# A state-space stage with its state taken over delta*x: four states by 32 channels in a tile, exponents summed on TensorE's four row strips

## The chip, the core and the metric

The kernel runs on one core of one Trainium2 chip. The metric is the device time of the whole program in microseconds (us). TensorE is written PE, VectorE DVE, ScalarE ACT, GpSimd POOL, and SyncE SP. Each engine works through its own list of instructions in order, and waits on semaphores that the others count up.

## What is computed

The program is a chain of six blocks (a state-space block, a convolution block, two graph blocks, a slice attention, two mixtures of experts). The change touches the first alone: twelve layers, for 8 images of 1024 tokens and 64 channels. One layer, cut to what matters:

```python
xn = layer_norm(x);  xp = xn @ proj + b;  z = silu(xp)
u0 = softplus(xp @ convf + b);  u1 = softplus(reversed(xp) @ convb + b)    # two directions
def ssm(x):                                   # x is u0, or u1 and then turned back
    delta, B, C = split(x @ dbc);  delta = softplus(delta @ dtp + b)
    h[t] = exp(delta[t] * A) * h[t-1] + delta[t] * B[t] * x[t]    # 64 channels x 16 states
    y[t] = sum over the 16 states of h[t] * C[t];  return y + x * D
out = ssm(u0) * z + ssm(u1) * z + x
```

`A` is -exp(A_log), of one value for each channel and state; `B` and `C` have one value for each token and state, the same for all channels.

## The kernel before

The stage is one function, `ssm_stage`, with a list of instructions for each engine, written out by hand. Two images make one pair, so that their 2 x 64 channels fill the 128 partitions. One *turn* is one layer of one pair: 12 layers by 4 pairs are 48 turns, and in a loop over turns the lists repeat. A turn has 32 *steps* (2 directions by 16 states, step `k`), each on tiles of 128 partitions by 1024 tokens:

- PE spreads row n of B over the channels, into one of two tiles `B_ps` (`copies`, L302, bfloat16), after the scan two steps ago has been done with it.
- DVE multiplies `B_ps` by `dx` (that is delta times x) in place (`input_part`, L616).
- ACT makes `dA = exp(delta * A)` straight from `delta`, with the column of A as its scale (`decay`, L455), into one of four tiles, up to three steps ahead.
- DVE runs the recurrence as one scan over 1024 tokens (`scan`, L630), backwards in time for the second direction.
- POOL multiplies the states by row n of C, which the DMA has spread over the channels (`output_part`, L535).
- PE adds that product into `y_ps` with an identity matrix, three steps later (`add_y`, L308).

Steps 5, 13, 21 and 29 (`ASIDE`) get their B row from the DMA; POOL multiplies it by `dx` (L541), and ACT writes the decay into `B_ps` (L460). Around these steps lie the *jobs* of the next turn (norm, projections, softplus, the splitting of B into three bfloat16 parts): PE makes one in the tile `pp`, ACT reads it, a step or more later comes the next (`prepare_next` and `prepare_backward`, each keyed by `k`). At the end of a turn DVE multiplies `y_ps` by z (`gate`, L636), and POOL adds to x.

The lines that set DVE's order, and ACT's:

```python
V.tensor_tensor(B_ps[k % 2][:, :], dx[dir_of(k)[0]][:, :], B_ps[k % 2][:, :], ALU.mult).then_inc(dbu_ready, 1)
V.tensor_tensor_scan(hst[k % DEEP][:, ::step], decayed[:, ::step], driven[:, ::step], 0.0, ALU.mult, ALU.add)
A(dA[k % DEEP][:, :], delta[d][:, :], ACT.Exp, scale=negA[:, n:n + 1]).then_inc(decay_ready, 1)
```

Of the kernel before, what the change touches and what calls it, by code (L numbers as in the profile page):

```python
# [51 lines left out]
def ssm_stage(nc, x_in, params, consts, selectors, c_rows, x_sb):  # L52

# [12 lines left out]

    pe_s = Steps("xc var fold xp cf cb dt0 BC0 rest0 low0 dt1 BC1 rest1 D0 low1 D1")
    act_s = Steps("xc sq lnv rstd fold A_exp D A_neg xn xp cf_abs cf_relu cf_exp cf_ln cb_abs cb_relu cb_exp cb_ln "
                  "dt_abs0 dt_relu0 dt_exp0 dt_ln0 C_copy0 B_hi0 B_mid0 B_parts0 "
                  "dt_abs1 dt_relu1 dt_exp1 dt_ln1 C_copy1 B_hi1 z B_mid1 B_parts1")
# [8 lines left out]

    pool_s = Steps("xhat u0 u1 delta0 dx0 delta1 dx1")

    with ExitStack() as ctx:
# [17 lines left out]
        relu, soft = some("relu", [P, L]), some("soft", [P, L])
        start = sb("start", [P, 12])

        u, delta, dx = some("u", [P, L]), some("delta", [P, L]), some("dx", [P, L])
        Bpart = [sb(f"Bpart_{d}", [96, L], bf16) for d in range(2)]
# [3313 lines left out]
```

## Time and profile before

| | |
|---|---|
| median of 3 runs | 10161.0 us (10157.07 to 10163.91) |
| the profiled execution, first to last instruction | 10143.9 us, with a mean granted PE clock of 0.912 of full speed |
| the state-space stage in it | from 562 us to 5963 us: 48 turns |
| busy in the stage's steady part | PE 84%, DVE 95%, ACT 63%, POOL 92% |

The profile has no time of its own for the profiled execution other than this span; the median of the runs is 17.1 us above it, which is what lies around the span. A busy share is the time in which an instruction of the engine was under way; the granted clock is what share of its full rate of 2.4 GHz the PE was given.

### The profile page before, as it was taken

The page shows a single profiled execution, that of the slowest core. Times are in us where ns is not written, and L with a number is a line of the kernel's source. Part 1 is how long each engine was busy: PE and PEld are TensorE (multiplying, and loading weights), DVE is VectorE, ACT ScalarE, POOL GpSimd, SP SyncE. Part 2 cuts the span into 40 slices and gives each one's busy share as a digit, 9 for nine tenths or more (in the row PEclk, how much of TensorE's full clock was granted, in tenths as well). Part 3 has the DMA queues.
Part 4 walks back from the last instruction along what each step waited for, and adds up shares of the span by engine and source line. Part 5 has one row for each costly group of instructions (what it writes and reads, how often), then busy time and mean ns, then how long its engine had stood idle before and what let it go on. Part 6 is the DMA issues. An engine that isn't in the chain of part 4 may idle for free. (4 is left out here: it accounts for less than half of the span.)

```text
span 10143.9 us, 112154 instructions
## 1 busy us (share of the span) xinstructions
PE 8072.4 (80%) x34375; PEld 3940.3 (39%) x34375; DVE 7637.6 (75%) x6811; ACT 5145.0 (51%) x6135; POOL 6836.4 (67%) x3865
## 2 busy tenths in 40 slices
PE   0158888888888888888888879799969999984769
PEld 0123333333333333333333333233347777763522
DVE  8769999999999999999999963377735555544144
ACT  0046666666666666666666633277725544431123
POOL 0059999999999999999999973400047777763047
PEclk9679999999999999999999989699969999985579
DMA  0056666666666666666666650000022222210022
GB/s 10 0 135 180 179 177 176 181 175 180 180 175 177 177 183 176 179 180 177 178 177 183 176 115 1 11 1 1 1 32 27 29 27 27 27 23 6 0 72 89
DMA packets 386408, 1065.36 MB, mean 105 GB/s; under 512 B 106626, under 2 KB 130050, under 8 KB 383890
## 3 DMA queue, kind: packets, MB, share of 16 engines
q1 hardware_dynamic: 338994, 1044.56, 39.1%
q0 software_dynamic: 47136, 17.04, 3.7%
q8 instruction: 181, 2.97, 0.1%
q14 instruction: 97, 0.79, 0.0%
HBM read 996.37 MB, written 63.50 MB: 104 GB/s over the span
## 5 line engine op out<-in xcount | busy, mean ns | idle before, releaser
L535 POOL TENSOR_TENSOR hC<-h,Cb 128x1024 f32<-128x1024 f32 x1536 | 3603.7, 2360 | 431.6 <-DVE h L630 399.4
L630 DVE TENSOR_TENSOR_SCAN h<-dA,B_ps 128x1024 f32<-128x1024 f32 x1344 | 3073.4, 2287 | 156.3
L308 PE MATMUL y_ps<-hC,con 128*128 128x512 f32 x6144 | 2969.4, 606 | 80.7 <-DVE gz L636 80.3
L455 ACT ACTIVATE dA<-delta,negA 128x1024 f32<-128x1024 f32 x1344 | 1537.3, 1146 | 1199.8 <-DVE h L630 1199.1
L616 DVE TENSOR_TENSOR B_ps<-dx,B_ps 128x1024 f32<-128x1024 f32 x1344 | 1623.5, 1208 | 167.1 <-PE B_ps L302 167.1
L308 PEld LDWEIGHTS y_ps<-hC,con 128*128 128x128 f32 x6144 | 1185.5, 194 | 1143.9 <-issue 940.8
L2696 POOL DMA_INDIRECT g_got<-scratch_node,g_idx x1152 | 1147.6, 996 | 359.9 <-issue 350.8
L302 PE MATMUL B_ps<-Bpart,sel 96*128 96x512 bf16 x2688 | 827.1, 390 | 648.0 <-DVE h L630 645.9
L2746 PE MATMUL g_pick<-g_third,g_hot 128*128 128x256 bf16 x10752 | 1262.2, 274 | 0.0
L2746 PEld LDWEIGHTS g_pick<-g_third,g_hot 128*128 128x128 bf16 x10752 | 1020.7, 98 | 204.5 <-issue 81.4
L2792 ACT ACTIVATE g_hot<-g_fill 128x512 bf16<-128x512 f32 x896 | 486.0, 594 | 650.1 <-PE g_fill L2729 649.2
L302 PEld LDWEIGHTS B_ps<-Bpart,sel 96*128 96x128 bf16 x2688 | 209.7, 99 | 1526.3 <-DVE h L630 1233.9
L2857 DVE COPY_PREDICATED g_pick<-g_bits,g_pick 128x512 f32<-128x512 int32 (+3 forms) x896 | 368.8, 412 | 536.8 <-PE g_pick L2746 508.6
L2541 POOL DMA_INDIRECT scratch_place<-r_adst,start_idx x64 | 63.1, 985 | 905.7 <-DVE r_adst L2576 886.4
L1387 ACT ACTIVATE g_both<-g_ab 128x1024 f32<-128x1024 f32 x512 | 497.2, 1023 | 207.8 <-PE g_ab L1309 207.3
L1309 PE MATMUL g_ab<-g_query,g_key 32*128 32x512 f32 x2048 | 492.5, 627 | 9.5 <-ACT g_both L1387 9.1
L1445 DVE TENSOR_REDUCE g_mrow<-g_top 128x1 f32<-128x1024 f32 x256 | 313.6, 1225 | 232.4 <-PE g_top L1337 223.3
L541 POOL TENSOR_TENSOR drive<-dx,drive 128x1024 f32<-128x1024 f32 x192 | 453.5, 2362 | 1.0 <-DMA drive<-scratch_c_rows 1.0
L630 DVE TENSOR_TENSOR_SCAN h<-B_ps,drive 128x1024 f32<-128x1024 f32 x192 | 434.9, 2265 | 0.0
L368 ACT ACTIVATE soft<-pp,par 128x1024 f32<-128x1024 f32 x192 | 213.1, 1110 | 412.3 <-PE pp L207 412.3
L2172 PE MATMUL o_ps<-o_con,o_key 128*128 128x128 f32 x224 | 50.3, 417 | 451.4 <-DVE o_key L2225 370.0
L592 POOL MEMSET start<- 128x1 f32 x1 | 0.1, 99 | 574.2 <-DMA soft<-in_selectors 574.2
(500 smaller groups left out, 11608.9 us busy)
## 6 DMA issues: line engine op xcount, KB each, us to landing
Cb<-scratch_c_rows SPq DMA_DIRECT2D x3072, 256.0 KB, 4.0
drive<-scratch_c_rows SPq DMA_DIRECT2D x384, 256.0 KB, 5.2
eb_share<-scratch_gate_rows SPq DMA_DIRECT2D x128, 256.0 KB, 3.5
scratch_c_rows<-BCrow SPq DMA_DIRECT2D x96, 256.0 KB, 4.0
scratch_edge<-g_out SPq DMA_DIRECT2D x64, 384.0 KB, 2.3
par<-in_ssm SPq DMA_DIRECT2D x48, 395.5 KB, 5.0
g_got<-scratch_node,g_idx POOLq DMA_INDIRECT x1152
scratch_place<-s_zero SPq DMA_DIRECT2D x4, 1024.0 KB, 10.4
```

What stands on the lines that cost most here:

```text
L302: last = nc.tensor.matmul(B_ps[k % 2][:, hs], sel[:, n, :], Bpart[d][:, hs], start=True, stop=True)
L308: last = nc.tensor.matmul(y_ps[:, hs], con[:, K_ID:K_ID + P], hC[k % DEEP][:, hs], start=(k == 0), stop=(k == STEPS - 1))
L455: A(dA[k % DEEP][:, :], delta[d][:, :], ACT.Exp, scale=negA[:, n:n + 1]).then_inc(decay_ready, 1)
L535: G.tensor_tensor(hC[k % DEEP][:, :], hst[k % DEEP][:, :], Cb[k % DEEP][:, :], ALU.mult).then_inc(prod_ready, 1)
L541: G.tensor_tensor(drive[:, :], dx[dir_of(k)[0]][:, :], drive[:, :], ALU.mult).then_inc(aside_dbu, 1)
L616: V.tensor_tensor(B_ps[k % 2][:, :], dx[dir_of(k)[0]][:, :], B_ps[k % 2][:, :], ALU.mult).then_inc(dbu_ready, 1)
L630: V.tensor_tensor_scan(hst[k % DEEP][:, ::step], decayed[:, ::step], driven[:, ::step], 0.0, ALU.mult, ALU.add).then_inc(scanned, 1)
L1309: last = M(pair_ps[h][:, halves[branch]], key[p % 3][rows, j * P:(j + 1) * P], query[p % 3][rows, halves[half]], start=True, stop=True)
L1387: A(both[g % 2][:, h, :, :].rearrange("p a t -> p (a t)"), pair_ps[h][:, :], ACT.Exp).then_inc(exped, 1)
L2696: nc.gpsimd.indirect_dma_start(out=got[g][:, j, :], out_offset=None, in_=node_tbl, in_offset=Off(ap=idx[b % 2][:, at + j:at + j + 1], axis ...
L2746: last = nc.tensor.matmul(to, ones[:, q, v, k, :], third[part][:, v * RESTS:(v + 1) * RESTS, :].rearrange("p r f -> p (r f)"), start=(v == ...
L2792: A(hot[unit_no(c, u) % 2][:, q, half * 2:half * 2 + 2, :, :].rearrange("p v k e -> p (v k e)"), full("match", (c, u), half, q)[:, :], ACT ...
```

## The change

The whole stage is written anew. The recurrence is divided by `dx`: with g = h / dx it reads g[t] = exp(delta[t] * A + log dx[t-1] - log dx[t]) * g[t-1] + B[t], and the sum over states of g * C is multiplied by `dx` once, at the end. So

- a tile holds 4 states by 32 channels. A *unit* (32 in a turn, `k`) is one direction, one half of the 1024 tokens, four states and one image; its tile is 128 by 1024 as before, the two halves of its columns being the two halves of the channels. Two units (both images) are a *couple*, `c`.
- `B_ps` is spread once for both halves, 128 by 512 (`inputs`, L304), and DVE's multiplication by `dx` is gone. DVE runs two scans over 512 tokens for a unit (L691); those of the second half of the tokens start from the last state of the first half.
- The exponent is now a sum over two matmuls: rates times `delta`, and `q` (the difference of the logarithms) times a stacking matrix. For a couple that is 8 matmuls in fp32 with 32 rows each, on PE's four row strips, into the four banks of `ring` (`exponents`, L286 and L289). ACT makes `dA` from `ring` (`decay`, L428).
- POOL multiplies by C for 26 of the 32 units, DVE for six (`ASIDE` = 3, 6, 15, 17, 20, 24, L699). PE sums the four states of a tile by a matmul with 32 columns, four of them side by side for a couple (`add_y`, L313), two couples late (`LATE = 2`).
- `pp` is half as wide (512 tokens), so each job comes in two halves, one in nearly every unit. `q` and its logarithms are new work for ACT and POOL, four products of `y_ps` with `dx` (L710) for DVE.

The core of the new lists (`jobs` stands for the tables `front` and `back`, keyed by unit):

```diff
-ASIDE = (5, 13, 21, 29)
-DEEP = 4
-PE_SHIFT, SHIFT, LATE = 3, 4, 3
+DECAYS, STATES, OUTS, ROWS = 4, 8, 4, 4
+LATE = 2
+ASIDE = (3, 6, 15, 17, 20, 24)
+front = {1: "rest1_0", 3: "rest1_1", 22: "rest0_0", 24: "rest0_1"}
+back = {0: "BC1_0", 1: "low1_0", 2: "BC1_1", 3: "low1_1", 4: "xc_0", 5: "xc_1", 6: "comb0",
+        7: "var_0", 8: "var_1", 9: "fold", 10: "sk_0", 11: "sk_1", 12: "xp_0", 13: "xp_1",
+        14: "cf_0", 15: "cf_1", 16: "cb_0", 17: "cb_1", 19: "dt0_0", 20: "dt0_1",
+        21: "BC0_0", 22: "low0_0", 23: "BC0_1", 24: "low0_1", 25: "dt1_0", 26: "dt1_1", 30: "comb1"}
...
-    def copies(k):
-        d, n = dir_of(k)
-        for hs in halves:
-            last = nc.tensor.matmul(B_ps[k % 2][:, hs], sel[:, n, :], Bpart[d][:, hs], start=True, stop=True)
-        last.then_inc(b_ready, 1)
-    def add_y(k):
-        for hs in halves:
-            last = nc.tensor.matmul(y_ps[:, hs], con[:, K_ID:K_ID + P], hC[k % DEEP][:, hs],
-                                    start=(k == 0), stop=(k == STEPS - 1))
-        last.then_inc(y_added, 1)
+    def unit(k):
+        d, hh, jq, b = k // NST, k // GROUP % 2, k % GROUP // 2, k % 2
+        return d, hh if d == 0 else 1 - hh, jq, b
...
+    def exponents(t, c, opened=False):
+        if c >= COUPLES:
+            t, c = t + 1, c - COUPLES
+        d, half, jq, _ = unit(2 * c)
+        ge(pe, e_read, t * UNITS + 2 * c)
+        if c == 0:
+            pe.wait_ge(pool_ahead, pool_a.after("q0", t))
+            pe.wait_ge(act_ahead, act_a.after("rates", t))
+        elif c == COUPLES // 2:
+            pe.wait_ge(pool_ahead, pool_a.after("delta1", t))
+            pe.wait_ge(pool_early, pool_e.after("q1", t))
+        for s in range(4):
+            M(ring[s // 2][:, halves[s % 2]], rates[strip(s), jq * P:(jq + 1) * P], delta[d][strip(s), halves[half]],
+              start=True, stop=False)
+        for s in range(4):
+            made = M(ring[s // 2][:, halves[s % 2]], stack[strip(s), :], q[d][strip(s), halves[half]],
+                     start=False, stop=True)
+            if s % 2 == 1:
+                made.then_inc(e_made, 1)
+    def inputs(t, k, last):
+        if k >= UNITS:
+            t, k = t + 1, k - UNITS
+        d, half, jq, b = unit(k)
+        if k == 0:
+            pe.wait_ge(job_read, serial(t - 1, "low0_1"))
+        elif k == NST:
+            pe.wait_ge(job_read, serial(t, "low1_1", last))
+        ge(pe, scanned, t * SCANS + 2 * (k - 2) + 2)
+        M(B_ps[k % 2][:, :], sel[:, 2 * jq + b, :], Bpart[d][:, halves[half]], start=True, stop=True).then_inc(b_made, 1)
+    def add_y(t, c):
+        if c % 4 == 0:
+            ge(pe, y_taken, t * GROUPS + c // 4)
+        for k in (2 * c, 2 * c + 1):
+            after_product(pe, t, k)
+        for s in range(4):
+            added = M(y_ps[strip(s), :], stack[:, 0:STRIP], hC[(2 * c + s // 2) % OUTS][:, halves[s % 2]],
+                      start=c % 4 == 0, stop=c % 4 == 3)
+        added.then_inc(y_added, 1)
...
+    def turn(t, first, last):
+        for k in range(UNITS):
+            c = k // 2
+            job(t, front.get(k), first, last)
+            if not (last and k + 1 >= UNITS):
+                inputs(t, k + 1, last)
+            if k % 2 == 0:
+                if c >= LATE:
+                    add_y(t, c - LATE)
+                elif not first:
+                    add_y(t - 1, c - LATE + COUPLES)
+            elif not (last and c + 2 >= COUPLES):
+                exponents(t, c + 2)
+            job(t, back.get(k), first, last)
...
-    def decay(k):
-        d, n = dir_of(k)
-        A(dA[k % DEEP][:, :], delta[d][:, :], ACT.Exp, scale=negA[:, n:n + 1]).then_inc(decay_ready, 1)
+    def decay(t, k):
+        if k >= UNITS:
+            t, k = t + 1, k - UNITS
+        act.wait_ge(e_made, t * UNITS + k + 1)
+        ge(act, scanned, t * SCANS + 2 * (k - DECAYS) + 2)
+        A(dA[k % DECAYS][:, :], ring[k % 2][:, :], ACT.Exp, scale=-1.0).then_inc(e_read, 1)
+    def argument(name, k, bias):
+        hs = in_half(name)
+        A(soft[k][:, hs], pp[:, :], ACT.Abs, bias=vec(bias))
+        A(relu[k][:, hs], pp[:, :], ACT.Relu, bias=vec(bias)).then_inc(job_read, 1)
...
+    def between(t, k):
+        if k == 8:
+            act.wait_ge(job_read, serial(t - 1, "var_1"))
+            A(rstd[:, :], rstd[:, :], ACT.Exp, scale=-0.5).then_inc(act_ahead, 1)
+        elif k == 11:
+            act.wait_ge(pool_ahead, pool_a.after("xhat", t))
+            A(xn[:, :], xn[:, :], ACT.Identity, bias=vec(V_LB), scale=vec(V_G)).then_inc(act_ahead, 1)
+        elif k == 12:
+            A(w_d[:, :], ident, ACT.Copy, scale=vec(V_D)).then_inc(act_ahead, 1)
+        elif k == 15:
+            logarithm(t, "cf", 0)
+        elif k == 17:
...
+    def turn(t, first, last):
+        for k in range(UNITS):
+            job(t, front.get(k), last)
+            if not (last and k + 2 >= UNITS):
+                decay(t, k + 2)
+            job(t, back.get(k), last)
+            early(t, k, first, last)
+            if not last:
+                between(t + 1, k)
...
-    def input_part(t, k):
-        dve.wait_ge(b_ready, inside((t, k)) + 1)
-        V.tensor_tensor(B_ps[k % 2][:, :], dx[dir_of(k)[0]][:, :], B_ps[k % 2][:, :], ALU.mult).then_inc(dbu_ready, 1)
+    def scan(t, k):
+        d = unit(k)[0]
+        step, end = ((1, HALF - 1), (-1, 0))[d]
+        dve.wait_ge(b_made, t * UNITS + k + 1)
+        dve.wait_ge(e_read, t * UNITS + k + 1)
+        after_product(dve, t, k - STATES)
+        for dh in range(2):
+            out = hst[k % STATES][:, halves[dh]]
+            begin = 0.0 if k // GROUP % 2 == 0 else out[:, end:end + 1]
+            V.tensor_tensor_scan(out[:, ::step], dA[k % DECAYS][:, halves[dh]][:, ::step],
+                                 B_ps[k % 2][:, ::step], begin, ALU.mult, ALU.add).then_inc(scanned, 1)
+    def output_aside(t, k):
+        dve.wait_ge(scanned, t * SCANS + 2 * k + 2)
+        dve.wait_ge(c_here[k // 2 % ROWS], t * (64 * COUPLES // ROWS) + 64 * (k // 2 // ROWS + 1))
+        ge(dve, y_added, t * COUPLES + (k - OUTS) // 2 + 1)
+        V.tensor_tensor(in_two(hC[k % OUTS]), in_two(hst[k % STATES]), spread(k), ALU.mult).then_inc(aside_ready, 1)
```

What this does to the order of the instructions. First PE, around two projections of a turn (of both listings the opening's turn, where no register arithmetic stands between). Before, from the second half of the backward convolution's job on: `pp` is a job, `B_ps` a spread row of B, `y_ps` an addition of a product `hC`.

```order
L302 MATMUL B_ps0<-Bpart_1,sel 128x512
L308 MATMUL y_ps<-hC_0,con 128x512 [waits prod_ready]
L308 MATMUL y_ps<-hC_0,con 128x512
...
L207 MATMUL pp<-xp,par 128x512 [waits act_done]
L207 MATMUL pp<-xp,par 128x512
L308 MATMUL y_ps<-hC_1,con 128x512 [waits prod_ready]
L308 MATMUL y_ps<-hC_1,con 128x512
```

PE after the change, the same projections, in units 14 to 17:

```order
L267 MATMUL pp<-xp,par 128x512 [waits job_read]
L304 MATMUL B_ps1<-Bpart_1,sel 128x512 [waits scanned]
L313 MATMUL y_ps<-hC_0,stk 32x512 [waits prod_ready]
L313 MATMUL y_ps<-hC_0,stk 32x512
L313 MATMUL y_ps<-hC_1,stk 32x512 x2
L267 MATMUL pp<-xp,par 128x512 [waits job_read]
L304 MATMUL B_ps0<-Bpart_1,sel 128x512 [waits scanned]
L286 MATMUL ring0<-delta_1,rates 128x512 [waits e_read]
L286 MATMUL ring0<-delta_1,rates 128x512
L286 MATMUL ring1<-delta_1,rates 128x512 x2
L289 MATMUL ring0<-q_1,stk 128x512 x2
L289 MATMUL ring1<-q_1,stk 128x512 x2
```

Between two jobs there now stands, by turns, an addition of four matmuls and a group of eight for the exponents, and the group has a wait of its own, for ACT to have read `ring` (`e_read`).

ACT at the same place. Before, its decays come from `delta` and wait for scans alone:

```order
L368 ACTIVATE soft_0<-pp,par 128x1024 [waits pe_done]
L369 ACTIVATE relu_0<-pp,par 128x1024
L476 REGISTER_ALU
L455 ACTIVATE dA_2<-delta_1,negA 128x1024 [waits scanned]
```

After, `sq`, `xc`, `soft_1` and `relu_1` are what it makes of a job, and `dA` what it makes of `ring`:

```order
L428 ACTIVATE dA_0<-ring0 128x1024 [waits scanned,e_made]
L433 ACTIVATE sq<-pp,par 128x512 [waits job_made]
L434 ACTIVATE xc<-pp,par 128x512
L428 ACTIVATE dA_1<-ring1 128x1024 [waits scanned,e_made]
L433 ACTIVATE sq<-pp,par 128x512 [waits job_made]
L434 ACTIVATE xc<-pp,par 128x512
L439 ACTIVATE sq<-sq 128x1024 [waits job_read]
L441 ACTIVATE sq<-sq,con 128x1024 [waits act_ahead]
L428 ACTIVATE dA_2<-ring0 128x1024 [waits scanned,e_made]
```

Every decay now stands behind the reading of a job that PE has to make first, and waits for PE itself (`e_made`).

DVE, where a scan is listed as SCALAR_TENSOR_TENSOR. Before, a product and a scan for each step:

```order
L616 TENSOR_TENSOR B_ps1<-dx_1,B_ps1 128x1024 [waits b_ready]
L629 REGISTER_ALU [waits decay_ready,dbu_ready]
L630 SCALAR_TENSOR_TENSOR h_3<-dA_3,B_ps1 128x1024 [waits prod_ready]
```

After, two scans of half the length for each unit:

```order
L195 REGISTER_ALU [waits e_read,b_made]
L691 SCALAR_TENSOR_TENSOR h_5<-dA_1,h_5,B_ps1 128x512 [waits prod_ready]
L691 SCALAR_TENSOR_TENSOR h_5<-dA_1,h_5,B_ps1 128x512
L685 REGISTER_ALU
```

The product has left DVE's list.

## Rows read from the trace of the kernel before

**Rows 1.** Stretches of the stage: length, busy time of each engine, granted clock, DMA

```profile
core 0: us, PE busy (x) PEld busy (x) DVE busy (x) ACT busy (x) POOL busy (x), PEclk, DMA share, GB/s
1300.00:2300.00 1000.00, 841.39 (x2137) 349.51 (x2136) 946.00 (x549) 631.79 (x629) 920.28 (x405) 0.97 0.68 178
```

**Rows 2.** The turn's last product on DVE, L636, all its instructions

```profile
L636 DVE TENSOR_TENSOR gz<-z,y_ps x48: 1211/1211/1222, 745.7 to 5959.4; 128x1024 f32<-128x1024 f32 x48
```

**Rows 3.** Costliest groups of the page: count, busy us, mean ns, idle before

```profile
L535 POOL TENSOR_TENSOR hC<-h,Cb 128x1024 f32<-128x1024 f32 x1536 | 3603.7, 2360 | 431.6 <-DVE h L630 399.4
L630 DVE TENSOR_TENSOR_SCAN h<-dA,B_ps 128x1024 f32<-128x1024 f32 x1344 | 3073.4, 2287 | 156.3
L616 DVE TENSOR_TENSOR B_ps<-dx,B_ps 128x1024 f32<-128x1024 f32 x1344 | 1623.5, 1208 | 167.1 <-PE B_ps L302 167.1
```

**Rows 4.** Timeline of the stage: start us, length us, instructions, idle before

```profile
2999.92 1.21 DVE L616 TENSOR_TENSOR B_ps<-dx,B_ps 128x1024 f32<-128x1024 f32 x1
3000.06 0.61 PE L302 MATMUL B_ps<-Bpart,sel 96*128 96x512 bf16 x2 [0.54 <-DVE h L630]
3000.50 1.88 PE L308 MATMUL y_ps<-hC,con 128*128 128x512 f32 x4
3001.25 2.29 DVE L630 TENSOR_TENSOR_SCAN h<-dA,B_ps 128x1024 f32<-128x1024 f32 x1
3003.45 1.21 DVE L616 TENSOR_TENSOR B_ps<-dx,B_ps 128x1024 f32<-128x1024 f32 x1
```

**Rows 5.** Timeline of the graph attention: matmuls on strips of PE

```profile
6801.64 1.06 PE L1323 MATMUL g_sum<-g_E,g_val 128*32 128x512 f32 x8
6802.64 0.70 PE L1337 MATMUL g_top<-g_plain,g_key 32*128 32x512 f32 x2
6802.65 0.70 PE L1309 MATMUL g_ab<-g_query,g_key 32*128 32x512 f32 x2
6803.17 0.59 PE L1337 MATMUL g_top<-g_plain,g_key 32*128 32x512 f32 x2
6803.18 1.44 PE L1309 MATMUL g_ab<-g_query,g_key 32*128 32x512 f32 x6
6804.55 1.12 PE L1355 MATMUL g_side<-g_tnT,g_ws 64*128 64x512 f32 x2
6805.60 0.70 PE L1337 MATMUL g_top<-g_plain,g_key 32*128 32x512 f32 x2
```

**Rows 6.** Timeline of the stage's opening: from PE to ACT and back

```profile
575.07 3.78 PE L295 MATMUL pp<-x_sb,con 128*128 128x512 f32 x4 [73.37 <-DMA soft<-in_selectors]
578.95 1.02 ACT L413 ACTIVATE xc<-pp 128x1024 f32<-128x1024 f32 x1 [1.27 <-PE pp L295]
579.87 1.02 ACT L414 ACTIVATE sq<-pp 128x1024 f32<-128x1024 f32 x1
580.94 0.50 PEld L207 LDWEIGHTS pp<-sq,con 128*128 128x128 f32 x2 [3.67 <-ACT sq L414]
```

**Rows 7.** ACT's groups by form: count, busy us, mean ns, idle before

```profile
L1387 ACT ACTIVATE g_both<-g_ab 128x1024 f32<-128x1024 f32 x512 | 497.2, 1023 | 207.8 <-PE g_ab L1309 207.3 <-DVE g_E L1438 0.5
L1410 ACT ACTIVATE g_key<-g_side,g_con 128x512 f32<-128x512 f32 x32 | 22.0, 688 | 48.2 <-PE g_side L1355 48.2
L374 ACT ACTIVATE soft<-soft 128x1024 f32<-128x1024 f32 x192 | 200.9, 1046 | 0.0
L376 ACT ACTIVATE soft<-soft,con 128x1024 f32<-128x1024 f32 x192 | 220.9, 1150 | 6.3
L401 ACT ACT_TABLE_LOAD x48 | 61.6, 1283 | 0.9
```

**Rows 8.** DVE's scans and 512-column products elsewhere, by form

```profile
L2905 DVE TENSOR_TENSOR_SCAN g_O<-g_R,g_X 128x660 f32<-128x660 f32 x64 | 98.0, 1531 | 2.2
L2885 DVE TENSOR_TENSOR_SCAN g_m<-g_penx,g_e 128x132 f32<-128x132 f32 x64 | 28.3, 442 | 2.2
L1812 DVE TENSOR_TENSOR eb_hid<-eb_silu,eb_ps 128x512 f32<-128x512 f32 x256 | 176.2, 688 | 230.2 <-ACT eb_silu L1792 230.2
```

**Rows 9.** Stretches of other stages, same columns as Rows 1

```profile
6571.00:7369.00 798.00, 728.44 (x4550) 268.65 (x4550) 598.72 (x567) 568.17 (x661) 0.00 (x0) 0.98 0.01 1
7400.00:7570.00 170.00, 121.14 (x480) 79.01 (x480) 49.38 (x67) 30.24 (x43) 85.17 (x81) 0.53 0.41 45
9380.00:9640.00 260.00, 186.93 (x908) 150.89 (x908) 45.79 (x150) 36.79 (x72) 0.00 (x0) 0.57 0.00 0
```

More of the change, by code:

```diff
@@ L101, in ssm_stage @@
+        rates = sb("rates", [P, QUADS * P])
         w_dt, w_d = sb("w_dt", [P, P]), sb("w_d", [P, P])
-        xc, sq, xp, z, gz = (sb(n, [P, L]) for n in ("xc", "sq", "xp", "z", "gz"))
+        xc, sq, xp = (sb(n, [P, L]) for n in ("xc", "sq", "xp"))
         xn, rstd = xc, sq
[L104 to L108, printed above, removed]
@@ L345, in _, with job @@
-                for k in range(STEPS - LATE, STEPS):
-                    pe.wait_ge(prod_ready, (TURNS - 1) * STEPS + k + 1)
-                    add_y(k)
+                    elif name[:3] == "dt1":
+                        pe.wait_ge(pool_ahead, pool_a.after("u1", t))
+                        product(w_dt[:, :], u[1][:, in_half(name)])
+                def job(t, name, first, last):
+                    if name is None:
+                        return
+                    if name in opening:
+                        if not last:
+                            ahead(t + 1, name)
+                    elif not (first and name == "comb0"):
+                        own(t, name, last)
@@ new lines, in _ @@
+                pe.wait_ge(loaded, 64)
+                pe.wait_ge(sel_set, 3)
+                for name in opening:
+                    ahead(0, name)
+                for c in range(2):
+                    exponents(0, c)
+                inputs(0, 0, False)
+                turn(0, True, False)
+                with pe.Fori(1, TURNS - 1) as it:
+                    turn(it, False, False)
+                turn(TURNS - 1, False, True)
+                for c in range(COUPLES - LATE, COUPLES):
+                    add_y(TURNS - 1, c)
@@ L508, in _ @@
+                for k in range(UNITS):
+                    for jobs in (front, back):
+                        if jobs.get(k) in opening:
+                            ahead(0, jobs[k])
+                    between(0, k)
+                for k in range(2):
+                    decay(0, k)
+                turn(0, True, False)
+                with act.Fori(1, TURNS - 1) as it:
+                    turn(it, False, False)
+                turn(TURNS - 1, False, True)
             @block.gpsimd
@@ L607, in _ @@
+                turn(TURNS - 1, False, True)
+                pool.wait_ge(job_read, serial(TURNS - 1, "comb1", True) + 1)
                 update(TURNS - 1)
```

819 lines of the change are left out of this document (389 added, 430 removed).

## The prediction

> **What bounds the kernel now.** I read the busy shares of the stage first. In its steady part DVE is at work 946 of 1000 us, POOL 920, PE 841 and ACT 632, with PE's clock granted at 0.97 of full [rows 1]. A turn's last product is at 745.7 us the first time and at 5959.4 us the 48th, so a turn takes 5213.7 / 47 = 110.9 us [rows 2]. The cost groups say what DVE does in it: 28 products of 1.21 us and 32 scans of 2.29 us [rows 3]. In the timeline a scan is followed by its next product after 2.20 us, and a product by the scan that needs it after 1.33 us [rows 4]: 3.53 us a step, or 28 x 3.53 + 4 x 2.2 + 1.2 = 109 us a turn. DVE is the bound. POOL has 44 operations of 2.36 us, 104 us. ACT and PE only wait for scans.
>
> **The change, engine by engine.** DVE loses the 28 products. A scan over 512 tokens isn't in the trace; scans of 132 and 660 columns take 0.44 and 1.53 us and the one of 1024 2.29 [rows 3, 8], so I take 1.22, and 1.13 from start to start (the 1024 one starts its successor 0.09 us before its end). A scan that begins from a stored state could cost more; the bounds are 1.10 (half of 2.20) and 1.53, the longer neighbour. 64 x 1.13 = 72.5 us, with six products of 1.21 us and six of 512 columns at 0.69 [rows 8] 84 us. POOL has 26 products with C and 10 others: 36 x 2.36 = 85 us; its products now read C with a repeated half, which no row shows, and for which I take the 2.36 of all its products, the lower bound (the upper is twice that, were the two halves two operations: 4.72). Both engines would be done in 85 to 90 us, some 20 less than now. If they set the pace this would be a large gain.
>
> They don't, I think, because PE and ACT now wait for each other in a ring. The diff has four facts. (1) `exponents(t, c + 2)`, at an odd unit 2c+1, waits until ACT has read both tiles of the couple before, that is for `decay` of unit 2c+3. (2) ACT does that decay at unit 2c+1, behind its reading of the job of unit 2c. (3) PE makes the job of unit 2c after `inputs` and `add_y` of that unit, and those after the exponents and the job of unit 2c-1. (4) Both lists are in order, and `ring` takes four of PE's eight banks, so there is one couple of it. So from one group of exponents to the next goes a closed chain:
>
> 1. The exponents: 8 fp32 matmuls, two passes each, four strips at once, so four rounds. The graph attention has four rounds on row strips: they start at 6802.64, the second 0.53 later, and the next group starts at 6804.55 [rows 5]: 1.91 us, with the change of tiling behind it.
> 2. The job of the odd unit, one fp32 matmul of 512 columns: 6804.55 to 6805.60, 1.05 us [rows 5].
> 3. `inputs`, one bfloat16 matmul: two take 0.44 us to the start of the next [rows 4]; one, with about 0.08 for the change of tiling, 0.30.
> 4. `add_y`, four fp32 matmuls on column strips, eight passes: 6801.64 to 6802.64, 1.00 us [rows 5].
> 5. The job of the even unit until ACT can start: 1.12 us recorded [rows 5] and 0.10 until ACT starts (578.85 to 578.95) [rows 6]: 1.22.
> 6. ACT reads it, twice (absolute value, relu): 0.688 us each on 512 columns [rows 7], starts 0.10 before the end of the one before as in [rows 6]: 2 x 0.585 = 1.17.
> 7. The decay, an exponential from PE's memory; the nearest is 1.023 us [rows 7], and PE starts 0.05 after an end of ACT's (580.89 to 580.94) [rows 6]: 1.07.
>
> The sum is 1.91 + 1.05 + 0.30 + 1.00 + 1.22 + 1.17 + 1.07 = 7.72 us a couple, and 16 couples are 123.5 us, where DVE has 84 us of work. Two steps take 6.9 us today.
>
> To this comes ACT's other work, between a job's reading and the next decay. At even units (8, 12, 20, 26) it delays the decay in full: the exponential of the variance 0.96, a copy of 0.3, two logarithm pairs of 1.08 + 1.05 (starts of 1.046 and 1.150 us operations [rows 7]): 5.5 us. At odd units (7, 9, 11, 15, 17, 25) stand a logarithm of 1.05, two table loads of 1.28 [rows 7] with the Silu 3.5, 1.15, two pairs 4.3, 1.05: 11.0 us. There PE is busy too, with items 3 to 5, 2.52 us, against 2.26 of ACT's own, so only 0.26 of each is covered: 9.4 us remain. Off go units without a job or with one read only once: 29 (3.0), 31 (1.6) and 18 (2.2) without a job, three single reads 1.8, and 1.1 net of the two-matmul jobs and `comb0`, which DVE reads: 7.5 us. 123.5 + 5.5 + 9.4 - 7.5 = 131 us. I take 130 at full clock, as a few of the odd units' operations will overlap POOL's waits.
>
> The clock: items 1 to 5 are PE's, 5.48 of 7.72. With 0.97 as now, 16 x 5.48 = 88 us grow by 2.7. PE will pause some 1.6 us in each couple, more than now, so I allow a little below that: 133 us a turn.
>
> The wait for the decay is new, and behind it on PE stand the job, the next `inputs` and `add_y`. DVE waits for `inputs`: it will show some 40 us a turn of waiting for `B_ps`, POOL as much. The DMA moves half the bytes (tiles of 32 partitions, not 64); its 0.68 share [rows 1] wasn't a bound, so that gives nothing. Adding two couples late is also hidden: the products of a couple are ready 2 units (some 8 us) before PE comes to them. If DVE were the bound, POOL's lag would count there.
>
> In total (133 - 110.9) x 48 = 1061 us. The opening and the last turn differ by some 10 us, which I leave out. On the profiled span of 10143.9 us that is 11205; the runs' median lies 17 us above the span, so 11220.
>
> **A rule against the strips.** [rows 5] has four passes, two of L1337 and two of L1309, starting within 0.01 us, and the next ones 0.53 and then 0.43 us on, as for single passes of plain matmuls (four in 1.88 us, [rows 4]). So four strips cost one pass, but the first round 0.10 more. The Trainium skill (TensorE: Matmul & The Clock Gate, section Measured speedup vs the span model) puts four row tiles at 3.07 times, not four. By it a round is 0.56 us, an estimate, and the sum is some 6.7 us a turn more, 11540.
>
> **Rivals.**
> - *The clock falls.* PE at 71 to 72% busy was granted 0.53 and 0.57 in two stretches of other stages, and at 91% 0.98 [rows 9]; half level is 1.2 GHz. After the change PE is busy about 65 to 75%. For: those rows. Against: at half clock PE's work nearly doubles and fills the pauses, and its pauses are short. At a mean of 0.80 the 88 us grow by 22: 150 us a turn less some overlap, 145, or 11800; at 0.90, 11450. Chance 0.15 for a mean below 0.88.
> - *Each round on strips costs like the first one*, 0.53 us: 0.31 a couple for the exponents and 0.1 for the addition, 6.5 us a turn, 11530. For: changes of tiling stand at every group here. Chance 0.08. The Trainium skill's figure above (TensorE: Matmul & The Clock Gate) would come to about the same.
> - *The strips don't overlap at all.* 16 passes of 0.43 are 6.9 us, 5 more a couple, 80 a turn: 15000. Against: [rows 5] has the same shapes, in distinct banks. Chance 0.04.
> - *A cheaper ring.* The starts and changes of tiling (0.10 and 0.09, some four a couple) lie behind other matmuls: 0.6 us less a couple, 123 us a turn, 10740. Chance 0.10.
> - *No ring: DVE and POOL set the turn.* This ends on the other side. Every engine's own work is under 90 us (PE about 85, ACT 69), and were ACT's decays never behind a job the turn would be 90 us and the time 9160. It decides from 6.9 us a couple down; for a gain 0.8 us must leave the chain, and all of its operations but the decay are in the trace at their price. Chance 0.07.
>
> The forecast as such has 0.56. The chances from these: slower 0.92, no change 0.01, faster 0.07, where 0.2% (20 us) is about what a measurement of this kernel can tell from none. The range from 10800 to 12000 leaves out the gain, the serial strips, and parts of the falling clock and of the cheaper ring, together 0.2.
>
> **What the new profile would show.** The ring: a turn of 130 to 135 us; PE idle before L286, released by ACT's `dA`, some 30 to 40 us a turn; ACT idle before its readings of `pp`, released by PE, 40 us; DVE under 70% busy and waiting for `B_ps`. The parts: scans of 512 at 1.22 us, eight matmuls of exponents in 1.9 us, decays at 1.02 us. The granted clock says which of the rivals it is. I am wrong if DVE is over 90% busy and no wait of PE's for ACT shows, if POOL's products are well above 2.36 us (POOL would then be bound from 3.6 us on), or if the strips run one by one.

## The result: 16% slower, inside the range, beyond the likeliest case

| | median us | runs | ratio to before |
|---|---|---|---|
| before | 10159.0 | 4 (10146.7 to 10163.9) | |
| after | 11805.9 | 4 (11798.1 to 11824.6) | 1.1626 [1.1609, 1.1642] |

The forecast was 11220 us with a range of 10800 to 12000. The sign and the cause (a ring between PE and ACT) held; the likeliest time was 586 us too low, and what happened is the first rival, the falling clock, on top of the ring.

The steady part of the stage comes first, as in [rows 1]; columns are the window, the busy time of PE, of PE's weight loads, DVE, ACT and POOL, the granted clock, the DMA share and GB/s. Then the first scans of a turn tell the period: I call a turn from here on the distance from the first scan of one turn to that of the next, (7504.6 - 653.3) / 47 = 145.8 us, where [rows 2] gave 110.9. The first instruction of the next stage (a MEMSET on POOL, L803 before and L880 after) starts at 5963.5 us before and at 7614.8 us after the change. So the stage ends 1651 us later: 34.9 x 48 = 1675, less what its first and last turn give back. The medians differ by 1647 us: the difference lies in this stage.

```profile
core 0: us, PE busy (x) PEld busy (x) DVE busy (x) ACT busy (x) POOL busy (x), PEclk, DMA share, GB/s
2500.00:3500.00 1000.00, 716.73 (x3319) 213.39 (x3319) 637.64 (x524) 500.70 (x634) 594.88 (x248) 0.87 0.23 65
3500.00:4500.00 1000.00, 717.08 (x3311) 213.79 (x3311) 639.72 (x523) 497.11 (x630) 598.29 (x249) 0.86 0.23 64
```

Every engine is less busy than before: DVE 64% where it was 95%, POOL 60% for 92%, PE 72% for 84%, and the granted clock is 0.87 for 0.97. Nothing is full, so waits set the pace. The largest of them in 3000 us, which are 20.6 turns (who waited, for whom, us in total, times, the longest):

```profile
engine line waited for: us in total, times, longest us
DVE h L691 <- PE B_ps L304: 927.1, 378, 9.8
PEld ring L286 <- ACT dA L428: 807.3, 247, 5.7
PE ring L286 <- ACT dA L428: 698.8, 267, 4.9
POOL hC L602 <- PE y_ps L313: 354.6, 97, 6.5
...
ACT rows L448 <- PE pp L267: 231.1, 84, 6.0
ACT dA L428 <- PE ring L289: 217.7, 63, 4.3
...
ACT sq L433 <- PE pp L267: 197.2, 81, 5.6
```

PE waits 698.8 / 20.6 = 34 us a turn for ACT's `dA`, DVE 45 us for PE's `B_ps`, ACT for PE's ring and jobs: each waits for the next one. The costly groups of the page, those that answer to [rows 3] and the ones that are new:

```profile
L602 POOL TENSOR_TENSOR hC<-h,Cb 128x1024 f32<-128x1024 f32 x1248 | 3091.0, 2499 | 907.6 <-PE y_ps L313 842.0
L691 DVE TENSOR_TENSOR_SCAN h<-dA,B_ps 128x512 f32<-128x512 f32 x1536 | 1782.4, 1206 | 1532.1 <-PE B_ps L304 1372.1
L691 DVE TENSOR_TENSOR_SCAN h<-dA,h,B_ps 128x512 f32<-128x512 f32 x1536 | 1864.0, 1262 | 939.6 <-PE B_ps L304 867.2
L286 PE MATMUL ring<-delta,rates 32*128 32x512 f32 x6144 | 1128.4, 810 | 1658.6 <-ACT dA L428 1612.7
L428 ACT ACTIVATE dA<-ring 128x1024 f32<-128x1024 f32 x1536 | 1540.1, 1017 | 528.8 <-PE ring L289 528.2
...
L289 PE MATMUL ring<-q,stk 32*128 32x512 f32 x6144 | 1155.6, 831 | 0.0
...
L313 PE MATMUL y_ps<-hC,stk 128*32 128x512 f32 x6144 | 837.0, 617 | 11.9 <-DVE hC L699 10.4
...
L699 DVE TENSOR_TENSOR hC<-h,Cb 128x1024 f32<-128x1024 f32 x288 | 682.1, 2368 | 0.0
L304 PE MATMUL B_ps<-Bpart,sel 96*128 96x512 bf16 x1536 | 616.4, 401 | 5.6 <-DVE h L691 5.5
```

The scans of 512 tokens take 1.21 us, and 1.26 us if they start from a stored state (forecast 1.22), the decays 1.02 (1.02). VectorE's six products take 2.37 us, not 1.21. Of the two halves of the exponents, L286 has a mean of 810 ns and L289 831, and that is where the missing time is, as a piece of the timeline shows. One couple's way round the ring, and the exponents behind it (start, duration, and in brackets the idle time ahead and who ended it):

```profile
3015.24 1.14 PE L286 MATMUL ring<-delta,rates 32*128 32x512 f32 x8
...
3016.20 1.04 PE L289 MATMUL ring<-q,stk 32*128 32x512 f32 x8
...
3017.17 1.13 PE L267 MATMUL pp<-sq,con 128*128 128x512 f32 x2
...
3018.13 0.38 PE L304 MATMUL B_ps<-Bpart,sel 96*128 96x512 bf16 x1
...
3018.44 1.06 PE L313 MATMUL y_ps<-hC,stk 128*32 128x512 f32 x8
...
3018.92 1.14 ACT L444 ACTIVATE lr<-dx,stk 128x1024 f32<-128x1024 f32 x1
...
3019.44 1.13 PE L267 MATMUL pp<-sq,con 128*128 128x512 f32 x2
...
3019.96 1.01 ACT L428 ACTIVATE dA<-ring 128x1024 f32<-128x1024 f32 x1
...
3020.86 0.69 ACT L483 ACTIVATE sq<-pp,con 128x512 f32<-128x512 f32 x1
...
3021.58 1.06 ACT L517 ACTIVATE sq<-sq 128x1024 f32<-128x1024 f32 x1
...
3022.54 1.01 ACT L428 ACTIVATE dA<-ring 128x1024 f32<-128x1024 f32 x1
...
3023.60 2.09 PE L286 MATMUL ring<-delta,rates 32*128 32x512 f32 x8 [2.82 <-ACT dA L428]
...
3025.47 1.79 PE L289 MATMUL ring<-q,stk 32*128 32x512 f32 x8
...
3027.19 0.48 PE L351 MATMUL pp<-par 64*128 64x128 f32 x2
```

The exponents start at 3015.24 and the odd unit's job at 3017.17: 1.93 us for four rounds (forecast 1.91). Job to input 0.96 (1.05), input to addition 0.31 (0.30), addition to the even unit's job 1.00 (1.00). ScalarE comes to that job only at 3020.86, 1.42 us after its start, since a logarithm of its own (L444) and the decay before stand ahead; it reads the job, makes the exponential of the variance (3021.58, the 0.96 us that the forecast had for unit 8) and at last the decay that PE waits for. It ends at 3023.55, PE starts at 3023.60: the ring closes after 8.36 us, and PE has paused for 2.82 of them. By the prediction's prices this couple costs 7.72 us, 0.96 for the exponential, some 0.2 for what PE's items don't cover of the logarithm, less 0.59 because ScalarE reads the job once and not twice: 8.3 us. The ring is as forecast.

But the exponents behind the pause last from 3023.60 to the next job at 3027.19: 3.59 us, not 1.93. The granted clock in the pause and in the group:

```profile
3020.80:3023.60 2.80, 0.00 (x0) 0.00 (x1) 2.80 (x3) 2.72 (x4) 2.80 (x2) 1.00 0.61 165
3023.60:3027.00 3.40, 3.40 (x16) 1.22 (x16) 1.87 (x2) 0.00 (x0) 3.40 (x2) 0.50 0.00 0
```

PE did nothing for 2.80 us at a granted clock of 1.00 and was then busy throughout at 0.50, the lower level of 1.2 GHz. In the window of 3000 us there are 330 groups of exponents: 144 took less than 2.1 us (mean 1.93) and 186 more (mean 3.30). Their mean is 2.70 us. Ahead of the stretched groups PE had paused for 3.05 us in the mean, ahead of the others for 1.01.

### The profile page after: what moved, and what is told of

It reads as the page before. It is cut to its first block and busy times, and to the rows that moved or that the text cites. A ratio compares the mean times of both kernels' runs of the same rounds, so it can differ in the third digit from the quotient of the medians.

```text
span 11822.7 us, 141133 instructions
## 1 busy us (share of the span) xinstructions
PE 8617.3 (73%) x46087; PEld 3576.5 (30%) x46087; DVE 7039.5 (60%) x7530; ACT 5255.3 (44%) x7189; POOL 6073.4 (51%) x3431
## 3 DMA queue, kind: packets, MB, share of 16 engines
q1 hardware_dynamic: 211538, 540.50, 16.5%
## 5 line engine op out<-in xcount | busy, mean ns | idle before, releaser
L602 POOL TENSOR_TENSOR hC<-h,Cb 128x1024 f32<-128x1024 f32 x1248 | 3091.0, 2499 | 907.6 <-PE y_ps L313 842.0
L691 DVE TENSOR_TENSOR_SCAN h<-dA,B_ps 128x512 f32<-128x512 f32 x1536 | 1782.4, 1206 | 1532.1 <-PE B_ps L304 1372.1
L691 DVE TENSOR_TENSOR_SCAN h<-dA,h,B_ps 128x512 f32<-128x512 f32 x1536 | 1864.0, 1262 | 939.6 <-PE B_ps L304 867.2
L286 PE MATMUL ring<-delta,rates 32*128 32x512 f32 x6144 | 1128.4, 810 | 1658.6 <-ACT dA L428 1612.7
L428 ACT ACTIVATE dA<-ring 128x1024 f32<-128x1024 f32 x1536 | 1540.1, 1017 | 528.8 <-PE ring L289 528.2
L289 PE MATMUL ring<-q,stk 32*128 32x512 f32 x6144 | 1155.6, 831 | 0.0
L286 PEld LDWEIGHTS ring<-delta,rates 32*128 32x128 f32 x6144 | 279.5, 213 | 2110.3 <-ACT dA L428 1867.5
L313 PE MATMUL y_ps<-hC,stk 128*32 128x512 f32 x6144 | 837.0, 617 | 11.9 <-DVE hC L699 10.4
L699 DVE TENSOR_TENSOR hC<-h,Cb 128x1024 f32<-128x1024 f32 x288 | 682.1, 2368 | 0.0
L304 PE MATMUL B_ps<-Bpart,sel 96*128 96x512 bf16 x1536 | 616.4, 401 | 5.6 <-DVE h L691 5.5
L289 PEld LDWEIGHTS ring<-q,stk 32*128 32x128 f32 x6144 | 416.8, 247 | 495.0 <-issue 495.0
L1414 PE MATMUL g_top<-g_plain,g_key 32*128 32x512 f32 x1024 | 313.1, 689 | 71.1 <-DVE g_mrow L1522 69.3
```

The lines of the kernel that those rows point to most:

```text
L286: M(ring[s // 2][:, halves[s % 2]], rates[strip(s), jq * P:(jq + 1) * P], delta[d][strip(s), halves[half]], start=True, stop=False)
L289: made = M(ring[s // 2][:, halves[s % 2]], stack[strip(s), :], q[d][strip(s), halves[half]], start=False, stop=True)
L304: M(B_ps[k % 2][:, :], sel[:, 2 * jq + b, :], Bpart[d][:, halves[half]], start=True, stop=True).then_inc(b_made, 1)
L313: added = M(y_ps[strip(s), :], stack[:, 0:STRIP], hC[(2 * c + s // 2) % OUTS][:, halves[s % 2]], start=c % 4 == 0, stop=c % 4 == 3)
L428: A(dA[k % DECAYS][:, :], ring[k % 2][:, :], ACT.Exp, scale=-1.0).then_inc(e_read, 1)
L602: G.tensor_tensor(in_two(hC[k % OUTS]), in_two(hst[k % STATES]), spread(k), ALU.mult).then_inc(prod_ready, 1)
```

## The experiments

Ten kernels, timed in 3 or 5 rounds each against the kernel before on the same chip. The theory (ring): exponents, job, inputs, addition, job, ScalarE's reading and decay form a closed chain, and what is above its 130 us a turn is exponents issued at half clock behind the chain's own pauses. The rivals: the clock alone makes the kernel slow; the products of VectorE and GpSimd slow each other and set the pace; or PE's work as such does.

**Ring, from ScalarE's side.** The decays of a couple both stand ahead of the reading:

```diff
 job(t, front.get(k), last)
-if not (last and k + 2 >= UNITS):
+if k % 2 == 0 and not (last and k + 2 >= UNITS):
     decay(t, k + 2)
+    decay(t, k + 3)
 job(t, back.get(k), last)
```

> ScalarE's list alone is changed: both decays of a couple stand at the even unit, ahead of its reading of that unit's job, where the changed kernel has one of them behind that reading. Nothing is added or taken away. Ring theory (TensorE's exponents and ScalarE's reading and decay follow each other in a closed chain, 7.7 us a couple at full clock): ScalarE's reading (1.17 us) leaves the chain and the additions and jobs of TensorE lie beside the decays, so a turn falls from 145.9 us to 112 to 120 us, the kernel from 11806 us to 10200 to 10600, and TensorE's idle time in front of the exponents from 34 us a turn to under 10. Clock theory (the changed kernel is slow mainly because TensorE is granted 0.86): the order of decays takes little away, 11600 or more. Theory of the products (VectorE and GpSimd slow each other and set the pace): no change, 11750 to 11850.

Measured: 10567.6 us, ratio 1.041 [1.0392, 1.0427], a turn 121.1 us at a granted clock of 0.93.

```profile
DVE h L692 <- PE B_ps L304: 408.5, 359, 3.6
PE ring L286 <- ACT dA L428: 335.0, 224, 3.9
```

Three quarters of the whole loss are gone by an exchange of two instructions in ScalarE's list: (11806 - 10568) / (11806 - 10159) = 0.75. PE's wait for `dA` fell from 34 to 335.0 / 24.8 = 13.5 us a turn (3000 us are 24.8 of its turns), not under 10, and the turn lies just above the 112 to 120 us expected.

**Ring or PE's work.** Twice the same 0.86 us of work a couple: inside the ring (the first four exponents twice), and in the pause ahead of the wait (the input matmul five times). Then, with the same edit, nine times:

```diff
 # first kernel, in exponents(t, c)
+for s in range(4):
+    M(ring[s // 2][:, halves[s % 2]], rates[...], delta[d][...], start=True, stop=True)
 for s in range(4):
     M(ring[s // 2][:, halves[s % 2]], rates[...], delta[d][...], start=True, stop=False)
...
 # second kernel, in inputs(t, k, last); third kernel: range(8 ...)
+for _ in range(4 if k % 2 == 0 else 0):
+    M(B_ps[k % 2][:, :], sel[:, 2 * jq + b, :], Bpart[d][:, halves[half]], start=True, stop=True)
 M(B_ps[k % 2][:, :], sel[:, 2 * jq + b, :], Bpart[d][:, halves[half]], start=True, stop=True).then_inc(b_made, 1)
```

> Each group of exponents gets its first four matmuls twice, the same operands into the same places, so TensorE has two rounds more per couple, 2 x 0.43 us at full clock, inside the suspected ring. Ring theory: all of it counts, 16 x 0.86 = 13.8 us a turn at full clock and 16 at the granted 0.86, times 48: 12450 to 12600 us. Clock theory: TensorE is busier and is granted more, so part comes back, 12100 to 12400. Theory of the products: TensorE has pauses in each couple that take in 0.86 us, 11800 to 11900.

> The same amount of work for TensorE as in the run that doubles four matmuls of the exponents, but in its pause: at odd units the input matmul is issued five times, not once (same operands, same place), 4 x 0.22 = 0.86 us a couple, directly ahead of the wait for the decay. Ring theory: the pause there is over 2 us, so the work is free, 11800 to 11900 us if the clock stays at 0.86. Clock theory: the pauses make the clock fall; with shorter ones the granted clock rises above 0.90 and the turn gets shorter, 11300 to 11600. If TensorE's own work set the pace, it would cost 13.8 us a turn, 12450.

> As the run that issues the input matmul of odd units five times, now nine times: 8 x 0.22 = 1.73 us of work for TensorE in its pause ahead of the wait for the decay, where the pause (reading 1.17 + decay 1.07 less inputs 0.3) is 1.9 us. Clock theory as part of the ring theory: what the changed kernel has above the 130 us of its ring at full clock are exponents issued at half clock after a pause (of the run with five, 108 of 342 groups took 3.55 us instead of 1.93; of the changed kernel 186 of 330 took 3.3). With the pause nearly closed fewer are, 134 to 139 us a turn at a granted clock of 0.95 or more, where the run with five had 140: 11250 to 11500 us. If the rest above 130 has another cause than the clock, the additional 0.86 us of work are at best free: 11530 to 11600. If the work no longer fits into the pause: 11700 and more.

Measured: inside the ring 12490.2 us, ratio 1.231 [1.2287, 1.2334], a turn 160.3 us, 14.5 more. In the pause 11533.6 us, ratio 1.136 [1.1341, 1.1379], a turn 139.9 us: 5.9 *less*, with more work. Nine times: 11462.3 us, ratio 1.1283 [1.1265, 1.13], a turn 138.1. The rows that tell it are the two halves of the exponents in the same window, for the changed kernel and then for the pause filled with four and with eight matmuls (count, busy us and mean ns, idle us ahead):

```profile
L289 PE MATMUL ring<-q,stk 32*128 32x512 f32 x2640 | 495.3, 829 | 0.0
L286 PE MATMUL ring<-delta,rates 32*128 32x512 f32 x2640 | 485.9, 812 | 715.9 <-ACT dA L428 698.8 <-ACT rates L537 16.6
```

```profile
L286 PE MATMUL ring<-delta,rates 32*128 32x512 f32 x2736 | 489.2, 791 | 501.6 <-ACT dA L430 498.9
L289 PE MATMUL ring<-q,stk 32*128 32x512 f32 x2736 | 436.1, 713 | 0.0
```

```profile
L286 PE MATMUL ring<-delta,rates 32*128 32x512 f32 x2776 | 427.1, 687 | 290.5 <-ACT dA L430 290.5
L289 PE MATMUL ring<-q,stk 32*128 32x512 f32 x2776 | 391.7, 636 | 0.0
```

```profile
2500.00:3500.00 1000.00, 855.82 (x4406) 289.41 (x4404) 668.24 (x549) 528.57 (x669) 621.50 (x259) 0.97 0.24 67
```

L289 goes from 829 to 713 and 636 ns, the granted clock from 0.87 to 0.93 and 0.97. Work that does nothing shortened the kernel, because it kept PE from pausing ahead of the exponents. That the clock takes part of the time is shown by this pair; that it isn't the whole is shown by the nine-fold run, which at 0.97, the clock of the kernel before, is still 12.8% slower. Its last 0.86 us gave 1.8 us a turn only. Less its stretched exponents the turn is 135 us, with the five-fold one 132, so some of the added work probably no longer fits into the pauses.

**Ring, from TensorE's side.** First the job of the odd unit goes ahead of the exponents (A); then the addition goes behind the even unit's job (B); then both (A + B), and both with ScalarE's exchange of above:

```diff
 inputs(t, k + 1, last)
-if k % 2 == 0: add_y(...)          # c - LATE
-elif ...: exponents(t, c + 2)
-job(t, back.get(k), first, last)
+job(t, back.get(k), first, last)   # A: ahead of the exponents
+if k % 2 == 1 and ...: exponents(t, c + 2)
+if k % 2 == 0: add_y(...)          # B: behind the even job
```

> TensorE's list alone is changed: the job of the odd unit is issued ahead of the exponents of that unit, so in the pause before them and not behind them. Ring theory: item 2 (1.05 us, 1.2 at the granted clock) leaves the chain of each couple: 16 x 1.1 to 1.2 = 18 to 20 us less a turn, 126 to 128 us, 10850 to 10950 us in all. Clock theory: the pauses become shorter too, so some more, to 10700. Theory of the products: no change, 11750 to 11850.

> The changed kernel with one move in TensorE's list: the addition of an even unit behind that unit's job; the odd job stays behind the exponents. Counted from the ring's list of items alone, the addition (1.00 us a couple) leaves the chain: 16 us a turn, 130 us, 11040. But then the even job comes up against a second condition, that ScalarE has read the odd job (1.27 us after its end), which inputs and addition (1.30 us) covered until now. By this finer ring theory almost nothing is gained: 142 to 146 us a turn, 11600 to 11850. Clock theory: no pause becomes shorter, no change, 11800.

> TensorE's list alone is changed: the job of the odd unit is issued ahead of that unit's exponents (as in the run before that moved it alone), and the addition of an even unit behind that unit's job. Ring theory: the chain is now exponents 1.91, inputs 0.30, even job 1.22, ScalarE's reading 1.17, decay 1.07 us, 5.67 a couple and 91 us a turn, and with the 7 us of ScalarE's other work 98; 100 to 106 at a granted clock of 0.93 to 0.97, so 9650 to 9950 us, below the kernel before the change (10153). Clock theory: if the clock stays under 0.90, 108 us a turn, 10030. Theory of the products: VectorE and GpSimd have 89 to 91 us of work a turn with the products as long as they were measured; if they and their waits set the pace, no gain over the run that moved the job alone, 10408.

> Both moves in TensorE's list as in the run with the job ahead and the addition behind, and besides both decays of a couple ahead of ScalarE's reading of the even job. Ring theory: the first two moves have taken the chain down to TensorE's own work, 5.6 us a couple; taking the reading out as well saves nothing but stretches in which both decays hold up the job instead: 9650 to 9950 us, within 1% of the run without the third move. If the reading and the decay in series still set the pace there, 1.17 us a couple are to be had, 19 us a turn: 9000 us.

| kernel | us | ratio to before | turn us | granted clock | exponents, mean us (over 2.1 us) | turn less their excess | turn less all slow matmuls |
|---|---|---|---|---|---|---|---|
| after | 11805.9 | 1.1626 [1.1609, 1.1642] | 145.8 | 0.87 | 2.70 (186 of 330) | 133.5 | 128.4 |
| A | 10407.6 | 1.0244 [1.0226, 1.0262] | 116.3 | 0.95 | 2.14 (52 of 414) | 113.0 | 111.9 |
| B | 11465.6 | 1.1283 [1.1264, 1.1302] | 138.7 | 0.91 | 2.52 (144 of 346) | 129.2 | 126.3 |
| A + B | 9771.3 | 0.9615 [0.9597, 0.9632] | 102.3 | 0.98 | 2.03 (29 of 468) | 100.7 | 100.6 |
| A + B, decays first | 10059.9 | 0.9909 [0.9892, 0.9925] | 108.7 | 0.94 | 2.18 (93 of 441) | 104.7 | 103.1 |
| decays first | 10567.6 | 1.0410 [1.0392, 1.0427] | 121.1 | 0.93 | 2.23 (76 of 396) | 116.4 | 113.3 |
| pause filled, five | 11533.6 | 1.1360 [1.1341, 1.1379] | 139.9 | 0.93 | 2.44 (108 of 342) | 131.7 | 130.8 |
| pause filled, nine | 11462.3 | 1.1283 [1.1265, 1.1300] | 138.1 | 0.97 | 2.11 (44 of 347) | 135.2 | 134.3 |
| exponents doubled | 12490.2 | 1.2310 [1.2287, 1.2334] | 160.3 | 0.86 | 3.83, at full clock 2.79 | 143.7 | 142.7 |

The last column but one takes off 16 times what the mean group of exponents is above 1.93 us (2.79 where it is doubled). In it the changed kernel is at 133.5 us (forecast for the full clock: 130), doubling adds 10 and A takes off 20.5. Doubling should add 13.8 and A take off 17 to 18 (16 x 1.05 to 1.1), so that column is good to some 3 us: other items are stretched too.

The last column counts these as well. Of PE's busy time between 2500 and 5500 us, 716 us of the changed kernel lie where the granted clock is 0.50: 524 us of exponents, 143 of jobs, 49 of inputs and additions. At the full clock they would take half, so the fallen clock costs up to 358 / 20.6 = 17.4 us a turn, 12.7 for the exponents and 4.7 for the rest. This is an estimate and an upper bound, since a stretched matmul can lie beside another wait. By this count the changed kernel is at 128.4 us, doubling adds 14.3 and A takes off 16.5, near the items' own prices. The filled pauses are at 130.8 and 134.3: there the added work no longer fits everywhere.

A gained more than expected, 29.5 us a turn where 18 to 20 were: 9 of them are the exponents at full clock (2.70 to 2.14 us, x 16), and up to 4 the other matmuls. B alone: the plain count of items (130 us) is refuted, as the finer one said, since the even job must now wait until ScalarE has read the odd one; still it gained 7 us and not 0 to 4, of which the exponents at full clock explain 2.9 and the other matmuls up to 2 (17.4 - 12.4 = 5.0 in all). The 2.1 left are as the finer count had them. A + B came out as expected, 9771 us, 3.85% below the kernel before: the two edits are worth 2035 us together, 1398 and 340 apart. In its profile the engines are full again:

```profile
2500.00:3500.00 1000.00, 860.39 (x4715) 269.62 (x4713) 900.15 (x743) 717.99 (x907) 845.21 (x352) 0.98 0.33 91
```

```profile
DVE h L691 <- PE B_ps L304: 282.9, 263, 2.0
...
PE ring L286 <- ACT dA L428: 211.4, 176, 3.3
```

A turn is 102.3 us, DVE is at 90% and waits 282.9 / 29.3 = 9.7 us a turn for `B_ps` (45 in the changed kernel). The third move was a miss: it isn't within 1% but 3.0% slower than A + B. 2.4 of the 6.4 us are stretched exponents and up to 1.5 more other stretched matmuls; that the other 2.5 are jobs whose reading stands behind two decays I only suppose, and why the clock falls more often there stays open too.

**The products.** All on GpSimd in the changed kernel, and two of 32 on VectorE in A + B:

```diff
-ASIDE = (3, 6, 15, 17, 20, 24)
+ASIDE = ()            # the changed kernel; in A + B: (6, 20)
```

> The changed kernel with all 32 products of a turn on GpSimd, none on VectorE. Ring theory: GpSimd gets 32 x 2.36 + 10 x 2.36 = 99 us of work in a turn of 146, VectorE loses 14; neither is in the ring, so 11770 to 11850 us, no change. Theory of the products (they lengthen each other: 2.37 us instead of 1.20 on VectorE, 3.3 instead of 2.35 on GpSimd, and this sets the pace): 6 to 14 us less a turn, 11150 to 11500. If GpSimd alone set the pace: six products more, 14 us a turn, 12480. In the profile GpSimd's products should all take 2.35 us.

> The fast order (job of the odd unit ahead of the exponents, addition behind the even unit's job) with two products a turn on VectorE, at units 6 and 20, not six. GpSimd then has 30 x 2.35 + 10 x 2.35 = 94 us of a turn's 102.4, VectorE 64 x 1.23 + 2 x 2.4 + 6 x 0.69 = 88 and not 97. Ring theory: the chain between TensorE and ScalarE still sets the turn, no change, 9730 to 9810 us. Theory of the products, which could hold here though it fell for the changed kernel: VectorE at 0.90 busy sets the pace, up to 5 us a turn less, 9530 to 9700. If GpSimd comes to bind through its waits: 9850 or more.

Measured: 11859.9 us, ratio 1.1665 [1.1645, 1.1684], and 9749.9 us, ratio 0.9597 [0.9584, 0.961]. The first is 0.3% above the changed kernel by the ratios to the kernel before (0.5% by the times) and 10 us above what was expected, far from the rivals' 11500 and 12480; the second is not to be told from A + B with certainty. The two engines do hold each other up, but that sets nothing here. Durations (min, median, max in ns) of VectorE's and GpSimd's products in the changed kernel, then of GpSimd's with none on VectorE:

```profile
L699 DVE TENSOR_TENSOR hC<-h,Cb x288: 1198/2402/3059, 676.1 to 7592.5; 128x1024 f32<-128x1024 f32 x144
```

```profile
L602 POOL TENSOR_TENSOR hC<-h,Cb x1248: 2331/2349/3357, 655.7 to 7604.1; 128x1024 f32<-128x1024 f32 x179
```

```profile
L602 POOL TENSOR_TENSOR hC<-h,Cb x1536: 2328/2348/2387, 656.9 to 7640.0; 128x1024 f32<-128x1024 f32 x192
```

The long ones of VectorE's are waits, not slower work. One pair from the timeline of the changed kernel:

```profile
3153.14 2.35 POOL L602 TENSOR_TENSOR hC<-h,Cb 128x1024 f32<-128x1024 f32 x1
3154.36 2.21 DVE L699 TENSOR_TENSOR hC<-h,Cb 128x1024 f32<-128x1024 f32 x1
```

GpSimd's product was under way first, takes its usual 2.35 us and ends at 3155.49; VectorE's ends at 3156.57, 1.08 us later. So it is with 287 of the 288: GpSimd had a product under way when they started, and they end 1.08 to 1.09 us after its end. The other way round it is the same: the 191 products with C that GpSimd started while VectorE's was under way end 2.20 to 2.23 us after VectorE's end.

## Why the prediction was right and wrong

**The bound before and the ring.** DVE did fall from 95 to 64% busy, and the turn is set by the ring. Shown from three sides: an exchange on ScalarE (-24.7 us a turn), an exchange on TensorE (-29.5), and equal work inside and ahead of the chain (+14.5 and -5.9). PE's items at full clock measured 1.93, 0.96, 0.31 and 1.00 us for 1.91, 1.05, 0.30 and 1.00: together 0.06 us off. The turn less its stretched exponents is 133.5 us, and less all stretched matmuls 128.4, for the 130 forecast.

**The clock: the step that failed.** "PE will pause some 1.6 us in each couple, more than now, so I allow a little below that: 133 us a turn." The allowance was 3 us and 15.8 were needed. The mean granted clock fell to 0.87; that case had 0.15 as a rival, and the argument against it ("at half clock PE's work nearly doubles and fills the pauses, and its pauses are short") didn't hold. The pause is a wait inside the ring, so slower work of PE only moves it; it is 698.8 / 330 = 2.1 us a couple, where 1.6 were forecast. And even its own price is too low: by the working of the rival (88 us of PE's work in the ring, over 0.87) the ring grows by 13 us less overlap, some 140 us a turn, 11600. The mean isn't what the chain sees. The clock falls behind a pause, the pause is the wait for `dA`, and what runs behind it is the exponents, the longest item of the ring: they were stretched by 2.70 / 1.93 = 1.40 where the mean clock says 1 / 0.87 = 1.15. That is 12.3 us a turn from the exponents alone. The other 3.5 us to the measured 145.8 fit under the up to 4.7 that jobs, inputs and additions at half clock can cost; how much of those lies on the ring, no run separates.

**The four strips.** At full clock the first two rounds take 0.96 us (3015.24 to 3016.20) and the last two 0.97, as [rows 5] had them; the rival of 0.53 a round fell. The Trainium skill (TensorE: Matmul & The Clock Gate, section Measured speedup vs the span model) has 3.07 times for four row tiles; by it four rounds would take 2.24 us, an estimate, and the measured 1.93 decides.

**VectorE's products.** 1.21 us was taken from a product that read `B_ps`; that one has one operand in PSUM, the new one both in SBUF. It takes 1.20 us in the one case of 288 in which GpSimd was idle throughout, and a median of 2.40 with GpSimd at work, because it waits for GpSimd's product to end; GpSimd's own, when they come second, go from 2.35 to 3.36 us at most. It is the wrong row for the term: VectorE has 93 us of work a turn (0.64 of 145.8), not 84, and 6 x 1.16 = 7 of the 9 us are these products. It cost nothing, since VectorE waits anyway. The Trainium skill says that GpSimd's SBUF interfaces contend with VectorE instructions that have two SBUF inputs (GPSIMD Engine Reference, section Specifications); this trace agrees, by 1.20 against 2.40 us.

**GpSimd's products, with the repeated half of C.** 2.35 us alone, 2.50 in the mean, near the lower bound of the 2.36 to 4.72 that the prediction left open.

**The other signs.** DVE waits 45 us a turn for `B_ps` (40 forecast), PE 34 for `dA` (30 to 40), DVE under 70%: as forecast. The turn was not: 145.8 for 130 to 135.

**What the change itself is worth.** VectorE's lighter list is real: with TensorE's order changed, the new layout is 3.85% faster than the old one. The loss belonged to the order of the instructions, not to the tiling: TensorE's order alone was changed for it.

## What to carry to other kernels

Before moving work between engines, follow one buffer around: if engine A may refill it only when B has read it, and B reads it behind something that A makes later, the period is the sum of that chain, whatever the busy shares say. Then look for what on the chain can be issued ahead of the wait; two exchanges in an in-order list were worth 2035 us here. And price a chain that has pauses at the clock of the stretch behind the pause, not at the mean of the stage.

## What the runs showed of the hardware

- The granted clock of TensorE stayed at 1.00 through a pause of 2.8 us and was 0.50 in the group of matmuls behind it. In this kernel the fall struck what was waited for: the exponents were stretched by 1.40 where the stage's mean clock was 0.87. With eight repeated matmuls a couple in the pauses the mean was 0.97.
- A useless input matmul repeated four times a couple in the pause shortened the kernel by 2.3% (11806 to 11534 us).
- A VectorE product of 128x1024 with both operands in SBUF takes 1.20 us alone and 2.40 in the median beside GpSimd, whose 2.35 us become up to 3.36. They take turns: whichever comes second ends a fixed time after the first one's end, VectorE's 1.08 us and GpSimd's 2.21 us.
- A scan of 512 tokens costs 1.206 us, and 1.262 if its start comes from a stored column.
